# GpSimd's first down tile moved ahead of the low parts, ScalarE's last two splits moved ahead of the transposed copies, and two waits of TensorE moved back

## The diff under test

GpSimd runs `early_down(0)` right behind `early_up(1)` and no longer between `x2_low(1)` and `x2_low(2)`. ScalarE norms and splits tiles 2 and 3 together, and only then copies tile 0 of x2T; the copy of tile 2 goes from ScalarE to VectorE, which makes that of tile 1 as well. The counts on the two copy semaphores follow. TensorE waits for Wo only behind the first two transposes of the attention result, and for the f16 identity, which GpSimd casts at the block's start, only ahead of the first `turn_x2`.

```diff
@@ block.tensor
-                pe.wait_ge(c_wo, 16)
-                pe.wait_ge(c_ident, 1)
                 turn_attn(0)
                 turn_attn(1)
+                pe.wait_ge(c_wo, 16)
                 for t in range(TT):
                     project(t)
                     if t + 2 < TT:
                         turn_attn(t + 2)
                     if t == TT - 2:
+                        pe.wait_ge(c_ident, 1)
                         turn_x2(0)
                 for t in range(1, LT):
                     turn_x2(t)
 
-                pe.wait_ge(c_x2T, LT - 1)
-                pe.wait_ge(c_x2T_dve, 1)
+                pe.wait_ge(c_x2T, LT - 2)
+                pe.wait_ge(c_x2T_dve, 2)
...
-                        pe.wait_ge(c_x2T, LT + 1)
-                        pe.wait_ge(c_x2T_dve, 3)
+                        pe.wait_ge(c_x2T, LT)
+                        pe.wait_ge(c_x2T_dve, 4)
@@ block.scalar
                 norm_x(1, 1, 2)
-                norm_x(2, 0, 1)
+                norm_x(2, 0, 2)
                 copy_x2T(0)
-                norm_x(2, 1, 2)
-                copy_x2T(2)
                 copy_x2T(3)
@@ block.vector
                 for t in NEW[3]:
                     add_bias(t)
                 copy_x2T(1)
+                copy_x2T(2)
@@ block.gpsimd
                 early_up(0)
                 early_up(1)
+                early_down(0)
                 x2_low(0)
                 x2_low(1)
-                early_down(0)
                 x2_low(2)
                 x2_low(3)
```

## The program it belongs to

```python
x = x + _layernorm(attn(_layernorm(x)) @ Wo.T + bo)          # Wo: 512 x 512
# feed-forward, w in {-1, 0, 1} by a threshold of 0.7 * mean|w|, times a scale per row
h = _layernorm(x)
gate = _bitlinear(h, gate_w, gate_scale)
up = _bitlinear(h, up_w, up_scale)
out = _bitlinear(silu(gate) * up, down_w, down_scale)
x = x + _layernorm(out)
```

## The kernel as it stood

| | before |
|---|---|
| time, median of 3 (us) | 464.29 |
| profiled execution: time / span (us) | 463.89 / 462.2 |
| PE busy | 412.1 us, 89% |
| DVE busy | 297.8 us, 64% |
| ACT busy | 223.9 us, 48% |
| POOL busy | 171.5 us, 37% |
| mean granted clock of TensorE | 0.963 |

### Its profile

The page is one execution under the profiler, slowest core; times in us unless marked ns, Lnnn a source line. Parts: engine busy times, 40 slices in busy tenths (PEclk is TensorE's granted clock), DMA queues, the critical chain, the costliest instruction groups (busy, mean ns, idle before and its releaser), DMA issues. The chain is left out here.

```text
span 462.2 us, 7519 instructions
## 1 busy us (share of the span) xinstructions
PE 412.1 (89%) x2874; PEld 232.6 (50%) x2874; DVE 297.8 (64%) x535; ACT 223.9 (48%) x285; POOL 171.5 (37%) x182
## 2 busy tenths in 40 slices
PE   1999996788999999999789959999999999999990
PEld 1778684553344444443344425555555545555460
DVE  6793894658889898985117836878854583232356
ACT  3478462416778778788612462242362343222212
POOL 4714895224343434343342399656560000000001
PEclk9999999787999999999989979999999999999997
DMA  7996069613111212110781011433200010000002
GB/s 267 405 421 273 2 228 341 196 56 101 40 56 52 59 51 64 44 37 4 248 269 54 0 47 50 128 95 94 69 0 1 0 67 26 0 2 0 1 0 91
DMA packets 32724, 45.47 MB, mean 98 GB/s; under 512 B 4272, under 2 KB 24752, under 8 KB 30768
## 3 DMA queue, kind: packets, MB, share of 16 engines
q1 hardware_dynamic: 32688, 44.99, 28.6%
HBM read 36.46 MB, written 8.39 MB: 97 GB/s over the span
## 5 line engine op out<-in xcount | busy, mean ns | idle before, releaser
L959 DVE TENSOR_REDUCE mx<-pair 128x4 f32<-128x512 f32 (+2 forms) x96 | 97.3, 1044 | 12.1 <-PE pair L636 11.5
L795 ACT ACTIVATE raw<-pair,scale_e 128x1024 f32<-128x1024 f32 x80 | 88.7, 1114 | 24.0 <-PE pair L650 23.7
L515 POOL TENSOR_SCALAR_AFFINE_SELECT raw<-raw 128x512 f32<-128x512 f32 x64 | 39.8, 634 | 73.0 <-ACT raw L795 73.0
L1195 PE MATMUL gate_ps<-x2T,gate_t 128*128 128x512 f16 x256 | 62.5, 388 | 1.9 <-ACT x2T L1235 1.9
L1195 PE MATMUL up_ps<-x2T,up_t 128*128 128x512 f16 x256 | 60.9, 381 | 0.0
L1456 DVE SCALAR_TENSOR_TENSOR hid<-up_ps,us_n,silu 128x512 f32<-128x512 f32 x32 | 24.0, 750 | 57.1 <-PE up_ps L1195 54.2
L1161 PE MATMUL down_ps<-w_sb,hidH 128*128 128x512 f32 x116 | 51.2, 442 | 0.9 <-DVE hidL L1463 0.9
L674 PE MATMUL o_ps<-raw,above 128*32 128x256 f32 (+2 forms) x640 | 48.1, 395 | 4.4 <-POOL raw L515 4.3
L1291 ACT ACTIVATE hidH<-hid 128x512 fp32r<-128x512 f32 x30 | 18.9, 631 | 65.8 <-DVE hid L1456 65.8
L1161 PE MATMUL down_ps<-w_sb,hidL 128*128 128x512 f32 x116 | 46.3, 399 | 0.0
L1548 POOL TENSOR_TENSOR home<-home,v_sb 128x512 f32<-128x512 f32 x1 | 1.5, 1524 | 113.3 <-ACT v_sb L1302 113.3
(11 more groups left out here) (148 smaller groups left out, 624.3 us busy)
## 6 DMA issues: line engine op xcount, KB each, us to landing
u_raw<-in_upT SPq DMA_DIRECT2D x16, 256.0 KB, 3.4
d_raw<-in_downT SPq DMA_DIRECT2D x16, 256.0 KB, 2.9
home<-in_upT SPq DMA_DIRECT2D x3, 1024.0 KB, 21.0
raw<-in_downT SPq DMA_DIRECT2D x3, 1024.0 KB, 8.0
home<-q_parts SPq DMA_DIRECT2D x32, 96.0 KB, 2.5
home<-k_parts SPq DMA_DIRECT2D x32, 96.0 KB, 2.5
v_sb<-in_x SPq DMA_DIRECT2D x8, 256.0 KB, 6.5
raw<-in_gateT SPq DMA_DIRECT2D x2, 1024.0 KB, 11.7
```

Of the source, the lines that this page charges most:

```text
L515: pool.affine_select(out=tri, in_=tri, compare_op=ALU.is_ge, fill=0.0, base=0, pattern=[[0, GH], [1, P]], channel_multiplier=-1).then_inc( ...
L795: act.activation(probs[:, g % 2, u, :, :], bank_of("exp", g, u)[:, :, :], ACT.Exp, scale=scale_e[:, 0:1]).then_inc(a_exp, 1)
L959: dve.tensor_reduce(maxima[:, :, pairs[0]:pairs[-1] + 1, r], bank_of("max", n, u)[:, :, 0:len(pairs) * w].rearrange("p a (j t) -> p a j t" ...
L1195: mm = pe.matmul(banks[a][:, :], w[:, kt, bass.ds(ht * P, P)], x2T[:, part, kt, b * L:(b + 1) * L], start=kt == 0 and part == 0, stop=kt = ...
```

## On the chip

New time over old: 0.9926, so faster.

| | before | after |
|---|---|---|
| median of 22 runs each (us) | 464.34 | 461.87 |
| mean of the same runs (us) | 464.85 | 462.02 |
| lowest to highest (us) | 461.43 to 468.46 | 458.58 to 465.62 |
| profiled execution: time / span (us) | 463.89 / 462.2 | 461.82 / 460.1 |
| mean granted clock, profiled execution | 0.963 | 0.966 |

The ratio of after to before is 0.9926, 95% interval 0.9905 to 0.9947: faster by more than half a per cent. (It leaves out the three slowest runs of after and the slowest one of before; over all runs the medians are 2.5 us apart and the means 2.8, give or take 1.2, so that the half per cent is clear of noise only without those four.)

What follows compares the result with a forecast made beforehand. The prediction took the latency chain ahead of TensorE's first gate product as the bound. Gains of 0.8, about 0.85 and 0.3 to 0.4 us made about -2.0 us, 464.3 to 462.2 us, range 459.8 to 464.2.

Steps and rivals of the forecast that it cites:

- ScalarE's copy out from between the splits: Ahead of the first gate product: ScalarE's 1.00 us copy of tile 0 leaves the splits of tiles 2 and 3; 0.8 us off.
- VectorE's short operations for 1/sqrt (the roots) without GpSimd beside them: VectorE's stage 2 roots: two short operations slowed beside GpSimd's down-tile comparisons recover; about 0.85 us comes back.
- The contention moved: Stage 0 roots: the down tile now beside them may hold TensorE some tenths ahead of the fifth projection, off the chain.
- VectorE's added copy: VectorE, copies of x2T: the copy it takes over ends before ScalarE's last one; no cost given.
- TensorE's start without the wait for the identity: Block start: TensorE no longer waits for the identity's cast; 0.3 to 0.4 us passes through the fourth projection into VectorE's chain.
- The clock: TensorE around the first gate product: another 2 us saved if shorter gaps keep it up; 1 to 2 us lost if it rises later.
- The way to no change: Ahead of the first gate product: clock rises no earlier, earlier start spent at the lower level, stage 0 contention adds tenths; 464.5 us.
- Without gaps to the end: From 273.74 us on, TensorE was said to run gapless, so the time hangs on when its first gate product starts.

## Looking back

### Why the prediction was nearly right, and what it left out

The change made the kernel faster: 461.87 us against 464.34, ratio 0.9926 (0.9905 to 0.9947). The main cause is a chain of latencies ahead of TensorE's first gate product that became about 2 us shorter. With TensorE's clock held at 2.4 GHz there by extra products in its pauses in both kernels, the changed one was still 2.1 us faster (460.67 against 462.77 us in the mean), and its chain 2.13 us shorter. The prediction said 462.2 us from a sum of 2.0 us. That sum held (1.96 us in the traces), but the forecast counted the clock as neutral, and between the two profiled executions it gave 0.98 us more. That these two are still just 2.1 us apart, as forecast, is luck: in the one after, the last block began 0.83 us later, which lies ahead of the change.

- **ScalarE's copy out from between the splits: 0.8 us predicted, 0.91 measured** (ScalarE's norm of tile 2 to the first gate product, TensorE's transposition of tile 3 apart: 6.14 us to 5.23). The prediction held the gain under the copy's length because GpSimd would then be bound by its own low part of tile 2. It was not: it finished that and waited another 0.21 us for ScalarE, so the gain is what ScalarE won. With this part alone it was 0.68 us, since GpSimd was then late with the low part of tile 2. With GpSimd's order alone, nothing of it came: GpSimd just waited 1.12 us for ScalarE.
- **VectorE's short operations for 1/sqrt (the roots) without GpSimd beside them: 0.85 us predicted, 0.81 measured** (15.52 us to 14.71, from the bias row of the fourth projection to the norm of tile 2), and 0.83 us with GpSimd's order changed alone (to 14.69). That kernel's times show no gain (median 464.59 us against 464.64); in its trace the stretches at the lower clock fell where they took the 0.83 us back. VectorE's operations on 128x2 elements that took 0.63 and 0.54 us fell to 0.16. The Trainium skill ("SBUF — State Buffer", section "Who interferes with whom") has a VectorE instruction with two SBUF inputs contend with a GpSimd instruction that reads SBUF. The trace agrees, and shows it at the new place too: below, the timeline after, where GpSimd's down tile now runs beside the roots of an earlier stage (stage 0). The `nmr` of 1.11 us ends at 250.18, with GpSimd's subtraction at 250.17:

```profile
247.34 1.59 POOL L1501 TENSOR_SCALAR w_sb<-d_raw,thr 128x512 fp32r<-128x512 f32 x1
247.52 0.54 DVE L123 TENSOR_TENSOR rtmp<-rstd,rtmp 128x2 f32<-128x2 f32 x1
...
249.01 1.16 POOL L1503 TENSOR_TENSOR w_sb<-below,w_sb 128x512 fp32r<-128x512 bf16 x1
249.07 1.11 DVE L1368 SCALAR_TENSOR_TENSOR nmr<-mv,rstd 128x2 f32<-128x2 f32 x1
...
252.28 3.70 PE L1121 MATMUL down_ps<-home,v_sb 128*128 128x512 f32 x8 [0.26 <-ACT v_sb L1229]
```

- **The contention moved, and cost nothing, as predicted.** TensorE waited 0.26 us for ScalarE's copy ahead of the fifth projection (last line above), but the chain had left TensorE for VectorE at the fourth projection, at 251.62 us. VectorE's added copy cost nothing either, as predicted: it ended at 270.44 us, ScalarE's last one at 272.14.
- **TensorE's start without the wait for the identity: 0.3 to 0.4 us predicted, 0.24 arrived.** The first projection began 0.48 us earlier in its block (1.90 us behind the start before, 1.42 after). It then ran 5.09 us and not 4.84, since more of it fell at the lower clock: about 2.9 us of it (the clock rose at 237.7 us) and not 2.5 (at 237.0). An earlier start into a low stretch is partly spent there. How much is left differs between executions: in the two kernels with filled pauses this stage shrank by 0.36 us (18.42 to 18.06).
- **The clock: counted as nothing in the sum, 0.98 us in the traces.** The prediction named both directions, with 2 us to be won if the clock stayed up. It did not stay up: it fell at 271.9 us, but rose at 275.3, where before it was low from 271.1 to 278. The transposition of tile 3 took 0.64 us and not 1.05, first gate and up 5.13 us and not 5.70. This is the term that was missing. What the pauses cost in all was measured apart: filling those of the kernel before with f16 products that fit took it from 464.85 to 462.46 us (ratio 0.9951, 0.9926 to 0.9977).
- **The way to no change did not come about.** It had the earlier start eaten up because the clock would rise no earlier; in the trace the rise came 2.7 us earlier in the span, 275.3 and not 278.
- **"Without gaps to the end" was too strong, but cost nothing.** Behind the first gate product TensorE waits once for VectorE, 0.9 us in both kernels, and its last product ends 11 us before the span does, in both.

The clock share is the less certain one. A single trace shows one execution, and the mean granted clock differs between executions of the same kernel. The mean granted clock was 0.9662 over 22 runs of the changed kernel, and 0.9627 and 0.9613 over 25 and 17 runs of the kernel before, taken in other batches. A straight line through all these runs, of time against clock with a step between the kernels, puts the changed one 1.5 us (plus or minus 0.5) lower at equal clock, and makes 0.004 of clock worth another 1.5 us. That is an estimate across batches, and why its 1.5 us at equal clock lies below the 2.0 us of the pieces stays open. Another comes from the means: 2.8 us between the two kernels, less the 2.1 us between the two with filled pauses, leaves 0.7. So the clock's average share is some 0.7 to 1.5 us, and it isn't settled closer than that. The Trainium skill ("TensorE: Matmul & The Clock Gate", section "What's actually happening") says that the monitor of the clock runs freely and doesn't start with the kernel, so the place of a transition differs from run to run; the runs' clocks of 0.959 to 0.974 for one and the same kernel agree with that.

That the changed kernel's clock is better on the average because its pauses are shorter is likely, not shown: the pause ahead of tile 2's transposition fell from 2.75 to 0.99 us and that ahead of tile 3's from 1.16 to 0.74, and filling the pauses altogether removed the low stretch in the traces of both kernels. Against it stands the kernel with only GpSimd's order changed: its pauses were 1.07, 1.65 and 1.12 us, shorter in all than before, and its low stretch was 6.8 us all the same. The removed waits of TensorE were not run alone; their 0.24 us is read from the traces.

### What to carry to other kernels

Where an engine that is otherwise full waits for a chain of short latencies, order each helper engine by what the chain waits for: work that nobody needs yet goes into the helper's earlier idle time, away from short VectorE operations that the chain needs. Both producers on the way (here ScalarE and GpSimd) must move for the full gain. Then add the clock: a pause in a busy TensorE costs its length and also the stretch at half clock behind it, here 2.4 us for three pauses of 5 us together. A forecast should give that term an expected value of its own when the change shortens the pauses, not leave it in the range.

### What the runs showed of the hardware

- The clock fell to 1.2 GHz though no single pause of TensorE there was longer than 2.75 us, and in the changed kernel though none was longer than 1.12 us. With f16 products of 0.22 us in the pauses it stayed at 2.4 GHz: the granted clock from 266 to 283 us was 0.80 before, 0.90 after, and 1.00 in both filled kernels.
- A GpSimd subtraction of two SBUF tiles held a VectorE operation on 128x2 elements to its own end (1.11 us for one that takes 0.16); a GpSimd comparison of 1.56 us held one for only 0.4 to 0.5 us. The held operation ended about 0.7 us behind the comparison's start in each such case (247.34 to 248.06 us in the lines above, 264.27 to 264.97 and 265.81 to 266.52 in the kernel before), and the next ones beside the same comparison took their usual 0.16 us. So in these traces a short VectorE operation was held when it began in the first 0.7 us of a comparison, or during a subtraction.
- The runs of one kernel spread by 7 us (458.58 to 465.62), more than the whole effect, and most of that goes with their mean granted clock (0.973 and 0.959 at the two ends, 0.37 us for each 0.001 by the straight line above). Parts of 0.2% could only be told by the pieces of the chain in the traces.
